# Head sums on TensorE in the attention over batches, and a new order around the first blocks of two expert stages

## The edit

In the attention, queries and keys are projected with features on the partitions: one matmul of 512 columns for each group in place of a bias matmul and four of 128. ScalarE copies the keys out of PSUM and adds the bias. VectorE's products are of the same size and use four buffers. The sums over heads are matmuls: the products are the stationary operand and `head`, a 128 x 16 matrix of ones and zeros, moves, 16 matmuls for each group of four batches. The mask is added as VectorE takes the sums from PSUM. In the experts, the power of a group is issued ahead of its gathers, the gathers' wait for statistics is gone, `shares` runs behind block 0 instead of block 1, and the third copy of expert weights comes behind the gates' products.

```diff
@@ batch_axis_attention
+    PL = 4
-    products = s.lanes("products", [T, GR // 2, OWN, D])
+    products = s.lanes("products", [D, GR // 2, OWN, T], n=PL)
+    head, k = s.sb("head", [D, H]), s.lanes("k", [D, GR, T])
+    sums_ps = [bank[:, 0:2, :].rearrange("t j (i h) -> t (j i) h", h=H) for bank in (op, qp)]
...
+            def sum_heads(g):
+                if g == 0:
+                    pe.wait_ge(head_ready, 1)
+                if g >= 2:
+
+                    pe.wait_ge(kept, g - 1)
+                for two in range(2):
+                    pe.wait_ge(product, 2 * g + two + 1)
+                    for b in range(2):
+                        for a in range(OWN):
+                            last = pe.matmul(sums_ps[g % 2][:, (2 * two + b) * OWN + a, :], products[(2 * g + two) % PL][:, b, a, :], head[:],
+                                             start=True, stop=True)
+                    last.then_inc(summed, 1)
...
-                    for b in range(OWN):
-                        last = pe.matmul(qp[:, b, :], xT[0][:, b * T:(b + 1) * T], w[:, 0, :], start=True, stop=True)
-                    last.then_inc(q_psum, 1)
+                    pe.matmul(qp[:].rearrange("t b d -> t (b d)"), w[:, 0, :], xT[0][:], start=True, stop=True).then_inc(q_psum, 1)
                 if g >= 2:
 
-                    pe.wait_ge(product, 2 * (g - 1))
-                pe.matmul(kp[g % 2][:], core.ones[0:1, :], brow[0:1, 1, :].unsqueeze(1).to_broadcast([1, GR, D]), start=True, stop=False,
-                          skip_group_check=True)
-                for b in range(GR):
-                    last = pe.matmul(kp[g % 2][:, b, :], xT[g % 2][:, b * T:(b + 1) * T], w[:, 1, :], start=False, stop=True,
-                                     skip_group_check=True)
-                last.then_inc(k_psum, 1)
+                    pe.wait_ge(k_ready, g - 1)
+                pe.matmul(kp[g % 2][:].rearrange("d b t -> d (b t)"), w[:, 1, :], xT[g % 2][:], start=True, stop=True).then_inc(k_psum, 1)
+                if g >= 1:
+                    sum_heads(g - 1)
...
+            sum_heads(GROUPS - 1)
+            pe.wait_ge(kept, GROUPS)
...
+                act.wait_ge(k_psum, g + 1)
+                if g >= 2:
+
+                    act.wait_ge(product, 2 * (g - 1))
+                act.activation(k[g % 2][:], kp[g % 2][:], ACT.Identity, bias=bqk[:, 1:2]).then_inc(k_ready, 1)
...
+                dve.tensor_tensor(S[:, :, :, own], sums_ps[g % 2].rearrange("t (b q) h -> t q h b", q=OWN),
+                                  mask[:, :, own].unsqueeze(2).to_broadcast([T, OWN, H, GR]), ALU.add).then_inc(kept, 1)
...
+            dve.tensor_reduce(head[:], core.ident[:].rearrange("p (h d) -> p h d", d=Dh), AX.X, ALU.add).then_inc(head_ready, 1)
...
+                    keys = k[g % 2][:, 2 * two:2 * two + 2, :].unsqueeze(2).to_broadcast([D, 2, OWN, T])
+                    dve.tensor_tensor(products[(2 * g + two) % PL][:], keys, q[:].unsqueeze(1).to_broadcast([D, 2, OWN, T]), ALU.mult).then_inc(product, 1)
                 if g:
                     masked(g - 1)
-                for two in range(2):
-                    dve.wait_ge(product, 2 * g + two + 1)
-                    first = g * GR + 2 * two
-                    dve.tensor_reduce(S[:, :, :, first:first + 2].rearrange("t q h b -> t b (q h)"),
-                                      products[two][:].rearrange("t b q (h d) -> t b (q h) d", d=Dh), AX.X, ALU.add).then_inc(summed, 1)
@@ sorted_experts
             for g in range(NGROUPS):
+                deviations(g)
                 for k in norm_group(g):
                     if k + LEAD < BLOCKS:
-
-                        pool.wait_ge(R.stats_ready, k + 1)
                         gather(k + LEAD)
-                deviations(g)
...
                 down(k)
-                if k == 1:
+                if k == 0:
                     shares()
...
-            for k in range(WL):
+            for k in range(WL - 1):
                 expert_weights(k)
             dve.wait_ge(R.parts_ready, 3)
             for part in range(3):
                 dve.tensor_tensor(marked_p[:, :, part, :], in_block[:], parts[:, part, :].unsqueeze(2).to_broadcast([T, B, BLOCKS]),
                                   ALU.mult).then_inc(R.marked_ready, 1)
+            expert_weights(WL - 1)
```

More of the change, by code:

```diff
@@ L1922, in batch_axis_attention @@
     loaded = given.tile
-    w, brow, grow = given.sb("w", [D, 3, D]), given.sb("brow", [T, 2, D]), given.sb("grow", [T, 3, D])
+    w, grow = given.sb("w", [D, 3, D]), given.sb("grow", [T, 3, D])
+    bqk, gqk = given.sb("bqk", [D, 2]), given.sb("gqk", [D, 2])
     for a, c in enumerate("qkv"):
@@ L1928, in batch_axis_attention @@
     for a, c in enumerate("qk"):
-        loads.append((brow[:, a, :], row_bc(I[f"L2_attn_b{c}"])))
+        loads.append((bqk[:, a:a + 1], col(I[f"L2_attn_b{c}"])))
+        loads.append((gqk[:, a:a + 1], col(I[f"L2_attn_gamma_{c}"])))
     bv, gv = loaded("bv", [D, 1], col(I["L2_attn_bv"])), loaded("gv", [D, 1], col(I["L2_attn_gamma_v"]))
@@ L1938, in batch_axis_attention @@
     xT = s.lanes("xT", [D, GR * T])
-    q, v = s.sb("q", [T, OWN, D]), s.sb("v", [T, B, D])
-    products = s.lanes("products", [T, GR // 2, OWN, D])
+    q, v = s.sb("q", [D, OWN, T]), s.sb("v", [T, B, D])
+    products = s.lanes("products", [D, GR // 2, OWN, T], n=PL)
+    head, k = s.sb("head", [D, H]), s.lanes("k", [D, GR, T])
     weighted = s.lanes("weighted", [T, CHUNK, 2, D], n=VL)
@@ L1947, in batch_axis_attention @@
     tp = [s.psum(f"tp{k}", [128, GR * T]) for k in range(2)]
-    kp = [s.psum(f"kp{k}", [T, GR, D]) for k in range(2)]
+    kp = [s.psum(f"kp{k}", [D, GR, T]) for k in range(2)]
     vp = [s.psum(f"vp{k}", [T, GR, D]) for k in range(2)]
     qp, op = s.psum("qp", [T, OWN, D]), s.psum("op", [T, OWN, D])
+    sums_ps = [bank[:, 0:2, :].rearrange("t j (i h) -> t (j i) h", h=H) for bank in (op, qp)]
     attended, y_ps, turned_ps = (op[:, 0:2, :], vp[0][:, 0:2, :]), (qp[:, 0:2, :], vp[1][:, 0:2, :]), tp
-    (step, weights_ready, turned, xT_ready, k_psum, v_psum, v_read, q_psum, q_ready, product, summed, shifted, exps, weighed, added,
+    (step, k_ready, head_ready, kept, weights_ready, turned, xT_ready, k_psum, v_psum, v_read, q_psum, q_ready, product, summed, shifted, exps, weighed, added,
      o_psum, o_ready, oT_psum, oT_ready, y_psum, var_eps, rstd, done) = [
-        s.sem(n) for n in ("step weights_ready turned xT_ready k_psum v_psum v_read q_psum q_ready product summed shifted exps weighed added "
+        s.sem(n) for n in ("step k_ready head_ready kept weights_ready turned xT_ready k_psum v_psum v_read q_psum q_ready product summed shifted exps weighed added "
                            "o_psum o_ready oT_psum oT_ready y_psum var_eps rstd done").split()]
@@ L2044, in _, with copy_rows @@
         def _(act):
-            for g in range(GROUPS):
+            def copy_rows(g):
                 act.wait_ge(turned, g + 1)
@@ L2050, in _ @@
                 act.activation(xT[g % 2][:], tp[g % 2][:], ACT.Copy).then_inc(xT_ready, 1)
[L2051 to L2055, removed]
+            copy_rows(0)
+            act.wait_ge(weights_ready, 4)
+            for g in range(GROUPS):
+                if g + 1 < GROUPS:
+                    copy_rows(g + 1)
+                act.wait_ge(k_psum, g + 1)
+                if g >= 2:
+                    act.wait_ge(product, 2 * (g - 1))
+                act.activation(k[g % 2][:], kp[g % 2][:], ACT.Identity, bias=bqk[:, 1:2]).then_inc(k_ready, 1)
+                act.wait_ge(v_psum, g + 1)
+                act.activation(v[:, g * GR:(g + 1) * GR, :], vp[g % 2][:], ACT.Copy).then_inc(v_read, 1)
             for a in range(OWN):
@@ L2078, in masked @@
                 dve.wait_ge(summed, 2 * (g + 1))
-                dve.tensor_tensor(S[:, :, :, own], S[:, :, :, own], mask[:, :, own].unsqueeze(2).to_broadcast([T, OWN, H, GR]), ALU.add).then_inc(step, 1)
-                links[0] += 1
+                dve.tensor_tensor(S[:, :, :, own], sums_ps[g % 2].rearrange("t (b q) h -> t q h b", q=OWN),
+                                  mask[:, :, own].unsqueeze(2).to_broadcast([T, OWN, H, GR]), ALU.add).then_inc(kept, 1)
             given.wait(dve)
             dve.tensor_tensor(w[:], w[:], grow[:], ALU.mult).then_inc(weights_ready, 1)
-            dve.tensor_tensor(brow[:], brow[:], grow[:, 0:2, :], ALU.mult).then_inc(weights_ready, 1)
+            dve.tensor_tensor(bqk[:], bqk[:], gqk[:], ALU.mult).then_inc(weights_ready, 1)
             dve.tensor_tensor(bv[:], bv[:], gv[:], ALU.mult).then_inc(weights_ready, 1)
@@ L2088, in _ @@
             dve.tensor_scalar(wo[:], wo[:], alpha[:, 0:1], None, ALU.mult).then_inc(weights_ready, 1)
+            dve.tensor_reduce(head[:], core.ident[:].rearrange("p (h d) -> p h d", d=Dh), AX.X, ALU.add).then_inc(head_ready, 1)
             dve.wait_ge(weights_ready, 4)
             dve.wait_ge(q_psum, 1)
```

(14 more changed lines are left out.)

## What the kernel has to compute

```python
# L2 attention: s, b, e = 32 batches, 128 tokens, 128 features; H = 16, D = 8
qkv = (jnp.einsum('sbe,fe->sbf', x, in_proj_weight) + in_proj_bias) * gamma
q, k, v = to_heads(split(qkv)); q = q / sqrt(D)
scores = jnp.einsum('bsd,btd->bst', q, k)              # causal over s
out = jnp.einsum('bst,btd->bsd', softmax(scores), v)
out = ((out * linear_alpha) @ out_proj_weight.T + out_proj_bias) * linear_gamma
# routed experts: each row goes to one of 8 experts
scores = max(softmax(logits)); idx = argmax(logits)
h = act(x @ w1[idx] + b1[idx]); out = (h @ w2[idx] + b2[idx]) * scores
```

## Baseline

| | |
|---|---|
| median of 3 runs | 1741.57 us (1739.21 to 1742.34) |
| profiled execution | 1748.2 us, span of its slowest core (core 7) 1746.4 us |
| spans of cores 0 to 3 | 1715.4, 1717.6, 1716.1, 1726.0 us |
| spans of cores 4 to 7 | 1726.9, 1737.8, 1729.6, 1746.4 us |
| busy on core 7: TensorE, VectorE, ScalarE, GpSimd | 74%, 67%, 50%, 46% |
| granted TensorE clock, mean | 0.849 to 0.857 of full |
| VectorE products / reductions of this attention, core 7 | 16 of 1213 ns / 16 of 1211 ns |
| the same, first and last start | 1276.4 and 1332.8 us |

### Profiler output for the unedited kernel

How to read it: one execution, slowest core, us unless ns; L and a number is a source line. 1 busy time by engine, 2 the same in 40 slices (tenths; PEclk the granted TensorE clock), 3 DMA queues, 4 the chain that set the end, 5 groups by cost and what they waited for, 6 DMA issues and landing times. The chain is left out here.

```text
span 1746.4 us, 35707 instructions; the slowest of 8 cores (1715.4 to 1746.4 us)
## 1 busy us (share of the span) xinstructions
PE 1297.1 (74%) x11964; PEld 1017.3 (58%) x11964; DVE 1162.2 (67%) x4111; ACT 865.0 (50%) x2515; POOL 801.4 (46%) x1198
## 2 busy tenths in 40 slices
PE   6878884767676784796756989759656768876878
PEld 5766673555555563794324777649645646665546
DVE  3568997999993787484994677567639544523532
ACT  3545554777772441464664788537411255222532
POOL 2789997666663651545432555546360010011100
PEclk9999996798986995798886999769858889867979
DMA  3000002340004001131024000042310300030000
GB/s 101 2 2 2 2 2 55 80 80 8 8 4 125 14 1 58 35 59 49 17 54 120 3 3 3 19 119 83 83 47 6 107 25 1 26 116 4 2 0 7
DMA packets 72565, 66.88 MB, mean 38 GB/s; under 512 B 15432, under 2 KB 65728, under 8 KB 71904
## 3 DMA queue, kind: packets, MB, share of 16 engines
q1 hardware_dynamic: 66784, 51.86, 11.1%
q0 software_dynamic: 5168, 11.87, 3.1%
q10 hardware_dynamic: 432, 0.86, 0.2%
HBM read 52.77 MB, written 11.80 MB: 37 GB/s over the span
## 5 line engine op out<-in xcount | busy, mean ns | idle before, releaser
L3865 DVE MATCH_REPLACE8 topk_W<-topk_m,topk_W 128x120 f32<-128x120 f32 x384 | 99.1, 276 | 0.0
L1830 DVE TENSOR_REDUCE L0self_mpad<-L0self_bank 128x8 f32<-128x1024 f32 x64 | 75.3, 1218 | 26.0 <-PE L0self_bank L1660 25.9
L3859 DVE MAX8 topk_m<-topk_W 128x8 f32<-128x120 f32 x384 | 80.4, 278 | 0.0
L1761 ACT ACTIVATE L0self_PT<-L0self_bank 128x1024 f32<-128x1024 f32 x64 | 62.1, 1021 | 34.7 <-PE L0self_bank L1673 34.7
L1344 ACT ACTIVATE L1x_PT<-L1x_bank,L1x_rn 120x1024 f32<-120x1024 f32 x64 | 71.1, 1111 | 14.7 <-PE L1x_bank L1242 14.7
L1660 PE MATMUL L0self_bank<-L0self_B,L0self_A 32*128 32x256 f32 x512 | 64.0, 423 | 10.4 <-ACT L0self_PT L1761 10.4
L3729 PE MATMUL topk_bank<-topk_diag,topk_P 128*120 128x128 f32 x256 | 42.9, 321 | 36.2 <-issue 28.9
L3686 POOL TENSOR_TENSOR topk_P<-topk_ex,topk_left 128x480 f32<-128x480 f32 x32 | 38.4, 1200 | 54.2 <-ACT topk_left L3789 54.1
L3729 PEld LDWEIGHTS topk_bank<-topk_diag,topk_P 128*120 128x120 f32 x256 | 36.5, 215 | 41.5 <-issue 41.4
L2567 POOL DMA_INDIRECT L0ffn_xb<-L0ffn_rows,L0ffn_source x39 | 41.2, 1056 | 40.8 <-DVE L0ffn_st L2833 16.7
L1660 PEld LDWEIGHTS L0self_bank<-L0self_B,L0self_A 32*128 32x128 f32 x512 | 46.7, 196 | 21.7 <-issue 17.1
(11 more groups left out here) (890 smaller groups left out, 4579.2 us busy)
## 6 DMA issues: line engine op xcount, KB each, us to landing
toeplitz<-s4d_kernel SPq DMA_DIRECT2D x8, 1024.0 KB, 8.6
L3experts_table<-in_L_experts SPq DMA_DIRECT2D x8, 514.5 KB, 8.9
soft_table<-in_L_experts SPq DMA_DIRECT2D x8, 514.0 KB, 8.8
L0ffn_W<-in_L_experts_w SPq DMA_DIRECT2D x1, 4096.0 KB
L1ffn_W<-in_L_experts_w SPq DMA_DIRECT2D x1, 4096.0 KB
L0ffn_finished<-L0ffn_z SPq DMA_DIRECT2D x9, 256.0 KB
L1ffn_finished<-L1ffn_z SPq DMA_DIRECT2D x9, 256.0 KB
L0ffn_rows<-X SPq DMA_DIRECT2D x1, 2048.0 KB, 9.1
```

The source lines that it names most:

```text
L1761: act.activation(PTs[n % 2][:, own], scores[:, own, :].rearrange("k j (c t) -> k j c t", t=T), ACT.Exp, scale=-scale).then_inc(P_ready[hal ...
L1830: dve.tensor_reduce(mpad[n % 2][:, own, 0:4], scores[:, own, :].rearrange("t j (c k) -> t j c k", k=T), AX.X, ALU.max).then_inc(max_ready, 1)
L3859: dve.max(m8[n % 2][:, q, h, :], W[n % 2][:, h, :] if q else scores[:, h, :]).then_inc(R.sorted_, 1)
L3865: dve.match_replace(W[n % 2][:, h, :], m8[n % 2][:, q, h, :], W[n % 2][:, h, :] if q else scores[:, h, :], TAKEN).then_inc(R.taken, 1)
```

## Timing with the edit

New time over old: 1.0109, so slower.

The kernel with the change takes 1764.74 us (median of 8 runs, 1754.41 to 1802.58), the kernel before 1741.95 us (8 runs, 1736.54 to 1777.03): a ratio of 1.0109, interval 1.0082 to 1.0136, so 19 us slower (14 to 24). In some executions one die ran at a lower clock than the other; the ratios leave those out, and where only such an execution is at hand (the profile with dense sums, most runs of the last experiment) only cores of the other die are read, or no ratio is given.

What follows compares the result with a forecast made beforehand. In the attention over batches the limit was to pass from VectorE to TensorE, at a mixture of its clock levels. From 1741.6 us, plus 12 for the attention, minus 6 for the experts: 1748 us, range 1731 to 1771.

Steps and rivals of the forecast that it cites:

- the attention's 12 us: Attention over batches: head sums moved to TensorE lose 15 to 20 us on an undisturbed core, about 12 on core 7.
- the experts' gain of 6 us: Expert stages: earlier gates' sum, 4 to 7 us for two, and earlier power, at most 2; together about 6 us gained.
- VectorE sets the pace before, TensorE after: Attention over batches: VectorE's 4.87 us a group falls under 3 without reductions; TensorE becomes the limit.
- 5.6 us a group at full clock, 11 at half, about 7.3 in the mixture: Attention over batches: TensorE's time a group at each clock level; with both mixed, 58 us and a 3 us drain.
- The term for the sums alone: Attention over batches: a group's 32 records of head sums take 3.3 us at full clock, 6.5 at half.
- Less on core 7, because that phase already had 18 us of holes there: Attention over batches, core 7: existing 18 us of holes reduce the loss from 15 to 20 us to about 12.
- The earlier gates' sum: Expert stages: VectorE starts block 0 some 3 us sooner, TensorE's gap shortens; 2 to 4 us a stage gained.
- The power ahead of the gathers: Expert stages: saves at most 2 us, since normalizing runs three blocks behind and gathers keep 12 blocks of lead.
- The strongest way to the other side: Whole kernel: TensorE keeps full clock, head sums hide, experts' gain stands alone: 1734 us; chance of faster 0.30.

Runs made afterwards that it cites:

- dense sums: Kernel with the new attention alone, head sums made by 4 matmuls of 512 columns a group past a stationary 128 x 128 matrix: 1739.44 us, ratio 1.0003.
- the last experiment: Whole change run again, 1806.55 us, and kernel before with GpSimd's order alone, 1789.34 us, beside the kernel before, 1742.19 us; no ratio given.

## Afterwards

### Why the forecast had the right sign and a third of the size

The forecast was 1748 us, 6 us slower; measured was 19 us slower. The sign was right and so was the mechanism of its main term. Two terms were mis-sized, and both errors made the forecast too low: the attention's 12 us, which measured 23 by itself, and the experts' gain of 6 us, which measured nothing by itself.

**The main cause.** TensorE became the limit of the attention over batches and ran at its lower clock for most of it. A group's head sums are 16 fp32 matmuls, each with a new stationary 128 x 128 operand and 16 moving columns. They take 3.64 us at the higher clock and 6.85 us at the lower. The phase of scores went from 43.6 to 73.7 us on core 0 while VectorE's busy time in it fell from 40.25 to 23.53 us; the granted clock went from 0.81 to 0.62. With the attention changed alone the kernel took 1.32% more (0.86 to 1.79), 23 us. With the sums made by 4 matmuls of 512 columns, 3.60 us a group, the clock in the phase was 0.99 on core 7, the phase 49.8 us there instead of 79.8, and the kernel took what it had taken before (ratio 1.0003). Why the clock stays low among narrow matmuls is not taken apart: the runs changed the number of loads and the columns of each matmul together.

**VectorE sets the pace before, TensorE after: right.** The reductions left VectorE, and its products then waited 28.7 us in the phase for keys. They came by ScalarE, but ScalarE waited for TensorE, which was busy 71.83 of 73.7 us. Halving the narrow matmuls, with ScalarE's step kept, took the median phase from 72 to 45 us.

**5.6 us a group at full clock, 11 at half, about 7.3 in the mixture: the price was right and the mixture too hopeful.** The two levels came out as estimated from the router's matmuls of 8 columns: one group of core 0 took 11.1 us at the lower clock throughout (from 1285.95 to 1297.05 us), and length times clock, 45.2 to 45.9 us over the cores, is 5.7 us a group at full clock. The term for the sums alone was a little low and not what the rows behind it give: 32 records of 0.12 us are 3.8 us and not 3.3; they measured 3.64. The forecast put the phase at 61 us against 40, a loss of 21, and wrote 15 to 20; the phase took 64.1 to 76.8 us, at 0.59 to 0.71 of full clock, and grew by 14 to 30 us. On core 0, whose whole phase had taken 43.6 us before, there was nothing to win even at full clock.

**"Less on core 7, because that phase already had 18 us of holes there": wrong.** It took the loss from 15 to 20 down to 12 us. On core 7 the phase did grow by only 14.7 us (62.1 to 76.8), but not because the sums went into the holes: the holes were TensorE's own, its matmuls coming one by one with up to 11.29 us between them that no other engine or DMA ended, and they were absent in the profile after (TensorE busy 75.07 of 76.8 us). The growth is small because the phase before was long by them. With the attention changed alone, core 7 went from 1737.8 to 1760.3 us by its medians, 22.5 us, and it or core 6 was the slowest in every run. The time is that of the slowest core, whichever that is: with the whole change it was one of the other die, with a phase that had been 45.3 and was 70.6 us. The holes of one core in one execution are no reserve.

**The experts' 6 us: one part put too high and one too low, 12 us in all for most cores, and none of it reached the time.** The earlier gates' sum moved the start of the blocks by 2 us on an undisturbed core (16.5 to 14.4 us from the indices), less than the 3 us estimated. The power ahead of the gathers was put at 2 us at most, on the argument that normalizing runs three blocks behind. In the second expert stage it had waited 6.5 us for that power on core 0, 5.9 us of it in one piece, since the power stood in GpSimd's queue behind gathers that waited in turn; with GpSimd's order changed alone (power first, gathers without their wait) the 39 blocks of that stage took 78.3 us there instead of 86.9. In all, the experts' new order took 12 us off the median core, but with it alone the kernel took 1742.75 us against 1742.78 (ratio 1.0, 0.9968 to 1.0031). Core 7, most often the slowest, won 3 us by its medians: in the profile its blocks of the first stage began 9 us earlier and ended 2 us later, with 7.9 us of new holes inside them and 6.1 instead of 3.8 us of waits for TensorE. With the whole change the slowest core even lost there: in the profile the blocks of core 2 in the two stages took 7.4 and 3.3 us more than before. Why most cores of one die take 84 to 91 us in the first stage when gathers no longer wait for statistics isn't shown; that they crowd some shared path is only argued, and it wasn't tried.

**The strongest way to the other side, full clock and 1734 us: it didn't happen, and the runs say what it would have needed.** At a clock of 0.99 the phase is 49.8 us with sums of 512 columns, and that kernel stands at the time of before, not under it. The 1734 us would have needed the experts' gain on the slowest core as well, and alone that gain gave a ratio of 1.0.

The Trainium skill, in TensorE: Matmul & The Clock Gate, section "What's actually happening", has the clock throttled by default and released by activity, with two states, 1.2 and 2.4 GHz. The trace agrees with the two levels (6.85 us at a granted clock of 0.50 and 3.64 us at 1.00 for the same 32 records). That busy means the upper level it does not bear out for these narrow matmuls, if busy is what the profile's records show: TensorE was busy 10.00 of 10.00 us at a clock of 0.50 in one stretch of the phase, and here the measurement decides. By the Trainium skill, same page, section "LDWEIGHTS (loading the stationary operand)", a load costs by its columns and not by its rows. The trace agrees: on core 0 before, a load of 1 x 128 took 184 ns and one of 128 x 128 took 192 ns (medians). No run varied the columns of a load.

### What to carry to other kernels

Before a reduction moves from VectorE to TensorE, count the stationary loads and not the multiplications: a record with 16 moving columns cost 0.11 us at full clock and 0.21 at half, and one with 32 columns cost the same (0.12 and 0.22), so let the data move and keep the small matrix still, if the layout can be had. Price such a stretch at both levels of the clock, and trust the upper one only if rows of the same width held it. A gain or a spare hole counts only if the slowest core has it: read the phase on all eight cores. Before idle time of the engine that is to get the work is counted as room, look at what ended it: a hole in which its own instructions were not issued takes nothing in. An engine's short, urgent instruction that stands behind waiting ones is worth moving (86.9 to 78.3 us for the blocks of one stage on one core), but what the freed engine then does has to be read on both dies.

### What the runs showed that was not expected

The clock changed within a group, and not with the work of the moment. In one group of core 0 a run of narrow sums took 3.94 us at a clock of 0.92, and the wide keys just ahead of it 1.91 us, at 0.50. Two groups on, it was the other way: the keys took 1.04 us at 0.99, the sums behind them 4.51 us at 0.79. These are the granted clocks of core 0 in stretches of the phase after:

```profile
1272.00:1282.00 10.00, 9.73 (x40) 8.72 (x41) 2.61 (x3) 1.28 (x2) 7.25 (x7) 0.50 0.16 46
1282.00:1292.00 10.00, 10.00 (x43) 8.97 (x43) 2.53 (x3) 1.88 (x3) 6.96 (x8) 0.50 0.16 46
1292.00:1302.00 10.00, 10.00 (x56) 8.97 (x57) 3.21 (x4) 1.88 (x3) 4.90 (x10) 0.67 0.26 70
1302.00:1312.00 10.00, 10.00 (x56) 8.93 (x55) 2.78 (x3) 2.97 (x5) 0.00 (x0) 0.71 0.01 4
```

TensorE has no idle time in the last three, and its clock is 0.50, 0.67 and 0.71. Cores that do the same work drew different mixtures, which is why the phase spreads from 64.1 to 76.8 us. With half as many narrow matmuls the clock rose to 0.88 at best, though TensorE was busy for less of the time (35.91 of 42.5 us on that core).

The other surprise is that a new order on one engine can split the dies, and not always the same way (die 0 was the slow one in the profile after, die 1 in the three later ones): with gathers freed of their wait, the first expert stage took 78.3 us on one die, the shortest seen, and 84 to 91 us on most cores of the other, where 80.1 to 80.8 us had been the worst before.
